# GpSimd makes every third product of dx with B in a selective scan, 29 of 96, in place of every fourth, 21 of 96

**Trace summary.** How to read it: one execution, slowest core, us unless ns; L and a number is a source line. 1 busy time by engine, 2 the same in 40 slices (tenths; PEclk the granted TensorE clock), 3 DMA queues, 4 the chain that set the end, 5 groups by cost and what they waited for, 6 DMA issues and landing times.

```text
span 744.4 us, 10522 instructions; the slowest of 8 cores (733.6 to 744.4 us)
## 1 busy us (share of the span) xinstructions
PE 592.9 (80%) x4132; PEld 321.1 (43%) x4132; DVE 520.0 (70%) x769; ACT 321.7 (43%) x427; POOL 359.4 (48%) x193
## 2 busy tenths in 40 slices
PE   1856449998837687979979976989978968998795
PEld 0555436663817522322332322332422446666564
DVE  3549924423267338999999999999999836577522
ACT  1249103332256054535936743746638232244331
POOL 4025033211000016799999996999999522121001
PEclk9986558997777699989999998999999898569969
DMA  6820170000102118942136980112121000000000
GB/s 156 234 55 4 31 214 2 0 1 0 55 1 52 36 52 198 246 101 87 59 89 158 218 200 20 55 31 55 29 56 28 1 0 2 1 1 13 11 1 22
DMA packets 28562, 47.94 MB, mean 64 GB/s; under 512 B 18089, under 2 KB 19330, under 8 KB 27586
## 3 DMA queue, kind: packets, MB, share of 16 engines
q1 hardware_dynamic: 28514, 47.27, 25.4%
HBM read 42.24 MB, written 5.01 MB: 63 GB/s over the span
## 4 chain that ended last, share of the span: by engine, by line
DVE 25%; issue 18%; PE 18%; ACT 2%; POOL 1%; DVEq 0%; ACTq 0%
DVE s_banks L1465 11%; DVE s_state L1476 8%; PE s_banks L1279 4%; PE s_banks L1772 2%; PE s_banks L1241 2%; PE s_banks L1799 2%; PE s_banks L197 2%; PE s_banks L1793 1%; PE s_banks L1743 1%; DVE s_c_rep L153 1%; PE s_banks L1733 1%; DVE w_bias L1625 1%; PE s_banks L1725 1%; PE s_banks L1236 1%; PE s_banks L1766 1%
## 5 line engine op out<-in xcount | busy, mean ns | idle before, releaser
L1545 POOL TENSOR_TENSOR s_state<-s_state,s_c_rep 128x1024 f32<-128x1024 f32 x95 | 222.1, 2359 | 24.9 <-DVE s_state L1476 24.8
L1279 PE MATMUL s_banks<-s_state,ident 128*128 128x512 f32 x384 | 189.7, 627 | 0.0
L1476 DVE TENSOR_TENSOR_SCAN s_state<-s_decay,s_banks 128x1024 f32<-128x1024 f32 x75 | 171.5, 2287 | 2.8 <-ACT s_decay L1364 0.3
L1279 PEld LDWEIGHTS s_banks<-s_state,ident 128*128 128x128 f32 x384 | 73.8, 198 | 104.1 <-issue 77.7
L1364 ACT ACTIVATE s_decay<-s_dt,s_a_neg 128x1024 f32<-128x1024 f32 x75 | 85.3, 1143 | 34.6 <-DVE s_state L1476 34.2
L1465 DVE TENSOR_TENSOR s_banks<-s_dx,s_banks 128x1024 f32<-128x1024 f32 x75 | 90.6, 1209 | 7.3 <-PE s_banks L1230 5.0
L1236 PE MATMUL s_banks<-s_rows,s_sel 96*128 96x512 bf16 x138 | 44.7, 408 | 35.2 <-DVE s_state L1476 35.2
L1364 ACT ACTIVATE s_banks<-s_dt,s_a_neg 128x1024 f32<-128x1024 f32 x21 | 23.5, 1118 | 81.9 <-DVE s_state L1476 81.8
L1236 PEld LDWEIGHTS s_banks<-s_rows,s_sel 96*128 96x128 bf16 x138 | 12.1, 103 | 87.8 <-DVE s_state L1476 62.9
L1533 POOL TENSOR_TENSOR s_b_rep<-s_dx,s_b_rep 128x1024 f32<-128x1024 f32 x21 | 49.4, 2353 | 0.0
L145 POOL TENSOR_TENSOR w_w_n_rstd<-w_w_n_var,minus_half 128x4 f32<-128x4 f32 x12 | 12.2, 1014 | 76.1 <-DVE w_w_n_var L140 76.1
(11 more groups left out here) (225 smaller groups left out, 961.2 us busy)
## 6 DMA issues: line engine op xcount, KB each, us to landing
s_c_rep<-scratch_rows SPq DMA_DIRECT2D x120, 128.0 KB, 4.2
s_b_rep<-scratch_rows SPq DMA_DIRECT2D x84, 128.0 KB, 3.0
tw_chunk<-in_tw SPq DMA_DIRECT2D x5, 1152.0 KB, 16.3
tw_chunk<-in_tw SPq DMA_DIRECT2D x2, 1536.0 KB, 26.3
scratch_parts<-s_part SPq DMA_DIRECT2D x2, 768.0 KB, 4.7
scratch_rows<-s_rest SPq DMA_DIRECT2D x2, 512.0 KB, 3.3
x<-in_x SPq DMA_DIRECT2D x2, 384.0 KB, 3.9
scratch_mix<-b_acc SPq DMA_DIRECT2D x3, 256.0 KB, 3.0
```

The lines of the kernel that those rows point to most:

```text
L1279: last = nc.tensor.matmul(ysum[:, half(h)], k.ident[:, :], state[:, t % RING, half(h)], start=(n == 0), stop=(n == NS - 1))
L1476: nc.vector.tensor_tensor_scan(state[:, t % RING, :], factor, term, 0.0, ALU.mult, ALU.add).then_inc(scanned, 1)
L1545: nc.gpsimd.tensor_tensor(state[:, t % RING, :], state[:, t % RING, :], c_rep[:, n, :], ALU.mult).then_inc(weighted, 1)
```

**Starting point.**

| | before |
|---|---|
| time, median of 3 runs | 747.52 us (742.1 to 747.78) |
| the profiled execution | 746.21 us |
| its span, slowest core | 744.4 us (the other cores from 733.6) |
| busy: TensorE / VectorE / ScalarE / GpSimd | 80% / 70% / 43% / 48% |
| the same in 390 to 410 us, in the scan | 87% / 99% / 65% / 100% |
| chain that ended last, largest shares by line | VectorE L1465 11%, L1476 8% |

**Reference program.**

```python
xs = _cross_scan(xc)                       # 4 directions of 1024 positions
x_dbl = jnp.einsum('bkdl,kcd->bkcl', xs, x_proj_weight)
dts, Bs, Cs = jnp.split(x_dbl, [R_RANK, R_RANK + N_STATE], axis=2)
dts = jax.nn.softplus(einsum(dts, dt_projs_weight) + dt_projs_bias)
def step(h_prev, t):                       # 16 states for each channel
    dA = jnp.exp(dt_t[..., None] * A)
    dBx = (dt_t * x_t)[..., None] * B_t[:, :, None, :]
    h = dA * h_prev + dBx
    y = jnp.einsum('bkdn,bkn->bkd', h, C_t)
```

**Modification.** The rule that says which tiles' products are GpSimd's goes from every fourth tile to every third: tiles 8, 11, ..., 92 in place of 11, 15, ..., 91. TensorE's spreading of B, VectorE's product, the DMA of B and the place of the decay follow the same rule.

```diff
 def by_pool(t):
 
-    return t % 4 == 4 - 1 and DIRECT + 2 <= t < TILES96 - 1
+    return t % 3 == 3 - 1 and DIRECT + 2 <= t < TILES96 - 1
```

**After the run.** Run time went up by 1.5%.

The kernel became slower. The median is 758.03 us (752.88 to 765.1, 4 runs) against 745.4 us of the kernel before (4 runs); the ratio is 1.0147, 95% interval 1.0093 to 1.0202, so about 11 us more, 7 to 15 by the interval. The profiled execution of the kernel after took 752.88 us, its span 751.1 us.

What follows compares the result with a forecast made beforehand. GpSimd was to become the scan's bound: its 18.5 us of new work nearly fits 19.3 us of idle time, and VectorE's 9.8 us relief turns into waits. The sum is nothing: 747.5 us, range 742.5 to 752.5 us.

Steps and rivals of the forecast that it cites:

- the bound moves: Scan stage: VectorE falls from 3.19 to 3.09 us per tile, GpSimd rises to about 3.21 us and becomes the bound.
- how much idle time can be filled: GpSimd in the scan: 19.3 us of idle time against 18.5 us of new work, all but an estimated 2 us fillable.
- the 2 us of idle time that cannot be filled: GpSimd's idle time in the scan: estimated part that new work cannot fill, with weightings ending about 1 us later.
- The prediction's own other side: Scan: idle time stays empty where VectorE holds GpSimd up; 758 us; slower by over 1% had chance 0.08.
- half of the other gaps: GpSimd's idle time in the scan outside the 5.44 us behind the bias; half of it stays empty in the slower case.
- the prediction's sum for that case: Slower case in the scan: about 11 us of GpSimd's new work left uncovered by idle time, giving 758 us.

**Why the prediction was wrong.**

**The main cause.** The changed scan is bound by GpSimd, and GpSimd could not put the new work into its idle time. Eight more products are 8 x 2.32 = 18.5 us; its idle time from the first weighting on fell only by 8.4 us, from 24.8 to 16.4 us between the slowest cores of the two traces. So its last weighting ends 9.7 us later after its first one (310.2 us before, 319.9 us after; 8.1 us later in the mean of the cores). The shown number: eight operations of the same shape whose results nobody reads, 1.9 us each, added to GpSimd in the kernel before with nothing else changed, made the scan 322.5 us instead of 315.9, against 323.1 us by the change, and the kernel 760.96 us.

**Right: the bound moves.** The forecast was that VectorE's work falls to 3.09 us a tile, GpSimd's rises to 3.21 us, and VectorE's relief turns into waits for GpSimd's products. It did: VectorE's products took 9.6 us less and its scans waited 9.8 us for GpSimd where they had waited for nothing. Where GpSimd had far less to do, with 24 of its 95 weightings cut to 32 of their 1024 columns, the scan with every third tile was 11.7 us shorter than with every fourth (302.4 against 314.2 us).

**Wrong: how much idle time can be filled.** The prediction said that VectorE can run up to three tiles ahead, so that GpSimd's idle time, that behind the bias preparation too, fills up but for 2 us. The runs showed 10.3 us unfilled, from the first product on, in the slowest core (8.6 us in the mean of the cores):

- 6.3 us behind the bias. An addition of the bias took 9.35 us while GpSimd worked without a gap, 0.55 us otherwise; it waited until GpSimd had nothing left to do. VectorE is not ahead after it: the lead is spent in that wait, whatever its length. In every core of the kernel before, of the kernel after and of the one with eight operations added, GpSimd stood idle behind the bias for 6.3 to 6.5 us, although the wait itself was anything from 5.1 to 9.6 us. With the bias moved ahead of the scan, those 6.3 us were gone and the scan was 5.8 us shorter.
- 4.0 us for the DMA of the first B (2.3 us in the mean of the cores). The product of tile 8 falls into the time in which the rows of C are loaded, and the prediction had given the wait for this load no term. With this load moved ahead as well, the scan was 1.0 us shorter again, at 316.3 us, and the kernel at 746.78 us against 747.68 us of the kernel before.

The term that failed is thus the 2 us of idle time that cannot be filled, which measured 10.3. The end gave 2.6 us back: the copy of the last sums began 3.8 us after the last weighting and not 6.4 us, since VectorE's final tile ended beside GpSimd's work: 9.7 - 2.6 = 7.1 us, between these two cores.

**The prediction's own other side was nearer.** It said that the change ends slower, at 758 us, if the idle time stays empty where VectorE holds GpSimd up, behind the bias and in half of the other gaps, and gave slower a chance of 0.08. Behind the bias it did stay empty. Of the other gaps half would have been 6.9 us; the scan lost 4.0 us instead, to a DMA. That the time came out at 758.03 us is in part luck, as the scan accounts for 7.3 us of the loss and the prediction's sum for that case had 11. The sign of the wait was in the trace of before: of four equal additions of the bias one took 5.1 us and the others 0.55.

**Open.** The scan accounts for 7.3 us of some 11 us, and the mean core is 7.4 us longer. The rest belongs to the slowest core, which stands further above the mean; behind the scan some cores take up to 13 us longer under a lower granted clock (0.50 for 30 us in the slowest core of the profiled execution). With the eight operations added to the kernel before, five of eight cores took 147 us there, too; in the kernel before one did. Whether the change has a part in that was not tried. Nor were the earlier bias and the earlier first B tried in the kernel before, so the runs show what the two waits cost the changed kernel, and not that every third tile is as good as every fourth with both taken away in each.

**What to carry to other kernels.**

When work goes from a full engine to one that is nearly full, count the idle time of the second one gap by gap, and for each gap ask what makes it: one that comes from its wait for the first engine at a given place is not filled by more work elsewhere. GpSimd's average of 48% busy for the whole span of the kernel before, or of 94% from 310 to 591 us in its scan, tells nothing of that. And look at the spread of a line's durations, not at its mean: one long instruction among equal short ones is a wait that the profile counts as busy time.

**What the runs showed of the hardware.**

VectorE's addition of two SBUF tensors waits for GpSimd's operations. It took 553 to 555 ns alone and 9349 ns when it met a run of them; four operations of GpSimd with no gap between them lay over it, and it ended 0.42 us behind the last. Products and scans with one operand in PSUM, 1210 and 2287 ns, kept their lengths beside a GpSimd that was full.

The addition does not always wait for the whole run. In the kernel before with 24 weightings cut, in all eight cores, the first addition took 1.9 us and ended behind one operation of GpSimd, ahead of the end of the next, which followed without a gap; in one core of the kernel after with eight weightings cut, all four got in so, at 1.03, 2.70, 2.69 and 2.69 us, and GpSimd's operations took 2.65 to 2.67 us in place of 2.36. What decides between the two is not shown. In both kernels of the comparison all eight cores had the long wait.

The other way round, a weighting of GpSimd that met the four additions under way took 3.74 us in place of 2.36 us, in the kernel after with 24 weightings cut:

```profile
451.67 1.95 DVE L1626 TENSOR_TENSOR w_bias<-w_bias,w_mask 128x384 f32<-128x384 f32 x4
...
452.07 3.74 POOL L1546 TENSOR_TENSOR s_state<-s_state,s_c_rep 128x1024 f32<-128x1024 f32 x1 [1.38 <-DVE s_state L1476]
```

The Trainium skill, page "SBUF — State Buffer", section "Who interferes with whom", states that a VectorE instruction with two SBUF inputs contends with a GpSimd instruction that reads SBUF, while one with at most one SBUF input, outside the 2-port performance modes, does not. The trace agrees on both (9349 ns for the first kind, 2287 ns unchanged for the second). The Trainium skill, page "SBUF — State Buffer", section "Summary: rules for kernel authors", has the second of the two to issue blocked until the first finishes. The additions of 1.9 and 2.7 us agree with that; the one of 9.35 us waited through four operations, and there the measurement decides.

The lengths of GpSimd's rows overstate their cost a little: rows of 2.36 us follow each other every 2.32 us.
